# Two layers of graph attention on one core: how s reaches DRAM, where layer two's shift comes from, and when the first tiles of h are made

## The chip, the cores and the metric

The kernel runs on one core of one Trainium2 chip. The metric is the device time of one execution in microseconds, lower is better. TensorE is called PE, VectorE DVE, ScalarE ACT, GpSimd POOL and SyncE SP, as in the profile.

## What is computed

The reference, cut to what matters (N = 4096 rows, D = 128 columns; `adj` is a 4096 x 4096 matrix of int32):

```python
h = jnp.maximum(_layernorm(x), 0.0)
# layer one: four kinds of edges, each with a row of W and a bias
e = einsum('knd,md->knm', h[None] * W[:, None, :], h) + b      # leaky_relu
alpha = where(adj == 1, e[0], ... adj == 4, e[3], -9e15)
x = x + softmax(alpha) @ h
h = jnp.maximum(_layernorm(x), 0.0)
# layer two
h = h @ W1
e = (h @ a1)[:, None] + (h @ a2)[None, :]                      # s and t, leaky_relu
e = where(adj > 0, e, -9e15)
x = x + elu(softmax(e) @ h)
```

`adj` holds 0 and 1, so of layer one's kinds only the first has edges. In the kernel, column 0 of the extended weights `w1x` gives s, column 1 gives t, and the other 128 give h @ W1. If a test on the device finds the data outside what the fast path covers, a flag starts a general path; it does not run here.

## The kernel before

**Layer one** goes over eight chunks c of 512 rows, and in a chunk over 16 steps k, each with two tiles of 128 nodes; a step is a pair p = 16c + k, 128 in all. For each pair PE makes the logits in one of two PSUM tiles `zp` (three float16 products per tile, lines 530 to 532, and four products with the mask, line 534). ACT takes two exponentials of it (`exps`, lines 772 and 773), DVE takes the larger (line 1052) and splits it into two float16 parts (lines 1057 and 1063), and PE multiplies these with h into `accs[c % 2]` (`mix`, lines 559 to 569), three pairs behind the logits. PE may write a `zp` again only when ACT has read it, so PE and ACT are never more than two pairs apart.

**The mask** comes from `adj` in blocks of 512 x 512, two pairs each. SP loads a block (1 MB) into a ring of three, ACT and POOL (DVE in chunk 0) convert half a block each into a ring of four, SP stores the converted block to DRAM (`mask_kept`, 0.5 MB), and layer two reads it back transposed. SP does all of this from one queue in program order: for block b it waits for both conversions, stores block b, then loads block b + 3.

**Between the layers**, the closing of chunk c - 1 is spread over the steps of chunk c on DVE (`close`, L1071 to L1092), then PE transposes u (`turn_u`, L575), ACT evicts it (`keep_uT`, L789), PE multiplies by `w1x` (`project`, L581), and two steps into the next chunk ACT evicts the product (`keep_hW`, L795 and L798) and DVE copies s and t of 512 rows into `st`, 128 partitions x 4 tiles x 2 (`keep_st`, L1097). In chunk c >= 2, ahead of block 3 of the chunk, SP stores s of chunk c - 2 (`store_s`, L354): 512 single float32 numbers, one for each partition and tile. In chunk 2 it stores t of chunk 0 in the same way (L386), then loads it back spread over all partitions (L390), and DVE takes its maximum (`set_top`, L1101): the shift of layer two's exponentials. `load_s` (L363) brings s of a chunk back, spread over all partitions, when layer two needs it.

**Layer two** goes over the same eight chunks: ACT makes relu(s + t) (L860), DVE compares with the transposed mask (`sides`, L1198 and L1199), PE multiplies (L613 to L662). In its chunk 0 what is left of chunks 6 and 7 of layer one is worked in between; its line 902 on ACT and the second half of the products wait for sums that PE makes at step 12 (`late_sums`).

**The start**: SP's queue holds x in eight loads, among them, after the first, three loads of layer one's weights (`w0T`, 512 single numbers; `w0all`, 256 KB; `bias0`, 16 bytes to each partition), then `adj`. DVE does `norm_stats(0)`, `prepare_w0` (L984 on), `norm(0)`, `norm_stats(1)`, `convert(0)`. ACT waits for `w_ready`, takes a square root, loads the table of exponentials, and then makes h of the first four tiles (`make_h(0)`, L752), which PE turns (L501).

## Time and profile before

| | us |
|---|---|
| three runs | 741.63, 742.65, 744.83 |
| median | 742.65 |
| the profiled execution | 749.21 |
| its span, first to last instruction | 747.4 |
| PE busy | 679.5 (91%) |
| DVE busy | 632.6 (85%) |
| ACT busy | 568.2 (76%) |
| POOL busy | 163.5 (22%) |
| mean granted clock of PE | 0.99 |
| layer one, chunks 1 to 7 (80.98 to 489.99) | 409.0 |

How to read it: busy times are unions of recorded instructions; PE's ends are modelled, so that a busy PE is not a PE at its peak. In the tables of stretches each row gives the stretch and its length, then the busy time of each engine with the number of its instructions, the granted clock of PE as a share of full speed, the mean busy share of the 16 DMA engines, and what they moved. A wait has the form engine, tile, line `<-` what released it. `remote` (in the chain, "another core or an unknown queue") is what the profile writes when none of its own records released the engine; this program has one core. `issue` is a gap with nothing to wait for in the records.

### The profile page before, as it was taken

How to read it: one execution, taken by the hardware profiler on the slowest of the kernel's cores; microseconds unless marked ns; L12 is line 12 of the kernel's file. 1: busy time of each engine (PE TensorE's matmuls, PEld its weight loads, DVE VectorE, ACT ScalarE, POOL GpSimd, SP SyncE). 2: the span in 40 equal slices, each digit the busy share in tenths (PEclk: the TensorE clock that was granted, in tenths of full speed). 3: DMA queues.
4: the chain of work that ended last, by engine and by line, in shares of the span. 5: the costliest groups of instructions: out<-in, count | busy, mean ns of one | idle time of the engine just before them, and what ended most of it. 6: DMA issues, size and time to landing. Idle time of an engine off the chain costs nothing.

```text
span 747.4 us, 17164 instructions
## 1 busy us (share of the span) xinstructions
PE 679.5 (91%) x6985; PEld 551.8 (74%) x6985; DVE 632.6 (85%) x990; ACT 568.2 (76%) x738; POOL 163.5 (22%) x126
## 2 busy tenths in 40 slices
PE   0899999959998998999998999989599999999995
PEld 0587877746776776776776776889488888888884
DVE  3699799857997997997997997996798898898883
ACT  3897788847878887887876887885697697697771
POOL 3344224202414513513511720210000000000000
PEclk9999999988999999999999999999999999999998
DMA  7779677599779779878859859917488868877810
GB/s 235 253 242 330 198 235 254 171 24 354 232 105 300 257 123 277 268 160 232 259 180 201 290 171 163 257 11 139 84 201 179 177 152 174 179 156 167 180 37 17
DMA packets 211780, 142.41 MB, mean 191 GB/s; under 512 B 140017, under 2 KB 177137, under 8 KB 211697
## 3 DMA queue, kind: packets, MB, share of 16 engines
q1 hardware_dynamic: 211056, 139.17, 73.7%
q0 software_dynamic: 640, 2.10, 0.8%
q8 instruction: 57, 0.93, 0.5%
q14 instruction: 27, 0.21, 0.1%
HBM read 72.03 MB, written 35.67 MB: 144 GB/s over the span
## 4 chain that ended last, share of the span: by engine, by line
PE 57%; issue 16%; DVE 11%; ACT 11%; another core or an unknown queue 4%; DMA 1%; SPq 0%; POOLq 0%; POOL 0%; DVEq 0%; ACTq 0%
PE zp L662 10%; PE accs L660 10%; PE accs L559 7%; ACT gentle L773 5%; PE zp L534 4%; PE zp L530 4%; PE zp L532 4%; PE zp L531 4%; DVE split L1063 3%; DVE prob L1052 3%; PE accs L562 2%; PE accs L563 2%; PE accs L565 2%; ACT steep L772 2%
## 5 line engine op out<-in xcount | busy, mean ns | idle before, releaser
L772 ACT ACTIVATE steep<-zp,shift,scale 128x1024 f32<-128x1024 f32 x128 | 154.2, 1205 | 93.3 <-PE zp L534 54.7
L662 PE MATMUL zp<-tables,split 128*128 128x258 f16 x784 | 173.0, 272 | 0.0
L660 PE MATMUL accs<-tables,mask 128*128 128x258 f16 x784 | 173.0, 273 | 0.0
L860 ACT ACTIVATE steep<-s_b,st 128x512 bf16<-128x512 f32 x256 | 160.5, 711 | 3.3 <-DVE split L1199 3.2
L460 POOL TENSOR_SCALAR mask<-adj_in 128x1024 bf16<-128x1024 int32 x64 | 123.1, 1930 | 154.9 <-PE zp L534 68.8
L773 ACT ACTIVATE gentle<-zp,shift,slope 128x1024 f32<-128x1024 f32 x128 | 153.7, 1201 | 0.0
L562 PE MATMUL accs<-hcat,split 128*128 128x129 f16 x672 | 120.4, 220 | 17.9 <-DVE split L1063 10.2
L1052 DVE TENSOR_TENSOR prob<-steep,gentle 128x1024 f32<-128x1024 f32 x84 | 109.9, 1308 | 29.3 <-ACT gentle L773 27.8
L534 PEld LDWEIGHTS zp<-far,mask 128*128 128x128 bf16 x1024 | 79.2, 98 | 63.8 <-issue 4.5
L565 PE MATMUL accs<-hcat,split 128*128 128x129 f16 x672 | 120.1, 218 | 2.2 <-issue 2.2
L563 PE MATMUL accs<-hcat,split 128*128 128x128 f16 x672 | 120.4, 222 | 0.0
L1198 DVE TENSOR_TENSOR mask<-steep,adj_in 128x1024 bf16<-128x1024 bf16 x128 | 87.7, 685 | 30.2 <-ACT steep L860 16.3
L1063 DVE TENSOR_TENSOR split<-prob,split 128x1024 f16<-128x1024 f32 x84 | 106.3, 1265 | 0.0
L530 PE MATMUL zp<-gT_hi,hT 128*128 128x512 f16 x256 | 97.7, 382 | 4.2 <-ACT gentle L773 3.7
L534 PE MATMUL zp<-far,mask 128*128 128x128 bf16 x1024 | 99.9, 220 | 1.7 <-issue 1.7
L532 PE MATMUL zp<-gT_hi,hT 128*128 128x512 f16 x256 | 97.8, 382 | 0.0
L531 PE MATMUL zp<-gT_lo,hT 128*128 128x512 f16 x256 | 97.7, 382 | 0.0
L1057 DVE CAST split<-prob 128x1024 f16<-128x1024 f32 x84 | 76.8, 915 | 14.2 <-PE accs L565 9.7
L1199 DVE TENSOR_TENSOR split<-steep,adj_in 128x1024 bf16<-128x1024 bf16 x128 | 87.4, 683 | 0.0
L660 PEld LDWEIGHTS accs<-tables,mask 128*128 128x128 bf16 x784 | 75.8, 97 | 10.7
L662 PEld LDWEIGHTS zp<-tables,split 128*128 128x128 bf16 x784 | 76.2, 97 | 10.0
L562 PEld LDWEIGHTS accs<-hcat,split 128*128 128x128 f16 x672 | 64.5, 96 | 17.0 <-DVE split L1063 13.6
(166 smaller groups left out, 1035.1 us busy)
## 6 DMA issues: line engine op xcount, KB each, us to landing
adj_in<-in_adj_dram SPq DMA_DIRECT2D x64, 1024.0 KB, 7.2
mask_kept<-mask SPq DMA_DIRECT2D x64, 512.0 KB, 3.6
xs<-in_x_dram SPq DMA_DIRECT2D x8, 256.0 KB, 7.9
s_b<-s_kept SPq DMA_DIRECT2D x8, 256.0 KB, 3.8
out_dram<-u POOLq DMA_DIRECT2D x8, 256.0 KB, 3.3
adj_in<-mask_kept SPq DMA_TRANSPOSE x32, 6.5
w0all<-in_L_gnn_W_dram SPq DMA_DIRECT2D x1, 256.0 KB, 4.3
s_b<-t_kept SPq DMA_DIRECT2D x1, 256.0 KB, 9.4
```

The source lines that it names most:

```text
L532: nc.tensor.matmul(dst, hT_lo[:, cols(t)], g_hi, start=False, stop=False, skip_group_check=True)
L534: mm = nc.tensor.matmul(dst[:, cols(j)], mask[:, (p // 2) % MASK_RING, j, cols(t % CB)], far[:, :], start=False, stop=(j == CB - 1), skip_ ...
L562: nc.tensor.matmul(dst, split[:, 0, r, blk], hcat[:, t, 0:TC], start=first, stop=False, skip_group_check=True)
L563: nc.tensor.matmul(dst[:, 0:D], split[:, 0, r, blk], hcat[:, t, TC:TC + D], start=False, stop=False, skip_group_check=True)
L565: mm = nc.tensor.matmul(dst, split[:, 1, r, blk], hcat[:, t, 0:TC], start=False, stop=False, skip_group_check=True)
L660: nc.tensor.matmul(U[j][:, 0:HT], over[:, r, blk], tables[:, 0, t, :], start=False, stop=(t == T - 1), skip_group_check=True)
L662: mm = nc.tensor.matmul(V[j][:, 0:HT], under[:, under_slot(c * K + k), blk], tables[:, 1, t, :], start=False, stop=(t == T - 1), skip_grou ...
L772: nc.scalar.activation(steep[:, r, :], zp[r][:, :], ACT.Exp, bias=shift[:, 8:9], scale=scale0[:, 0:1])
L773: nc.scalar.activation(gentle[:, r, :], zp[r][:, :], ACT.Exp, bias=shift[:, 9:10], scale=slope0[:, :]).then_inc(exped, 1)
L860: ins = nc.scalar.activation(relu[:, n % RELU_RING, i * CW:(i + 1) * CW], s_b[:, c % 2, :], ACT.Relu, bias=st[:, t, 1:2])
L1052: nc.vector.tensor_tensor(to, steep[:, r, :], gentle[:, r, :], ALU.max).then_inc(maxed, 1)
L1063: nc.vector.tensor_tensor(split[:, 1, p % SPLIT_RING, :], prob[:, p % 2, :], split[:, 0, p % SPLIT_RING, :], ALU.subtract).then_inc(p_low, 1)
```

## The change

- `st` (128 x 8 for a chunk) is turned by one PE transpose (`turn_st`) into 8 rows of 128 in a free part of an `accs` tile, ACT copies it to SBUF (`keep_rows`), and SP stores the eight rows of 512 bytes (`st_kept`) in one DMA. The PE step is at k = 5 (after the logits of step 8), ACT's at k = 8, SP's store ahead of block 6 in place of block 3. For the last two chunks the steps are in layer two's chunk 0.
- `load_s` reads 4 runs of 512 bytes for each partition in place of one of 2048, and doesn't wait for `top_made`.
- t of chunk 0 isn't stored and loaded: PE multiplies column 1 of `w1x`, spread to 128 columns, with `uT` (`spread_t`, right ahead of the first `project`), DVE reduces the PSUM tile at the start of chunk 2 (`set_top`), and PE waits for it before it goes on.
- `project`, `mix1_opening` and `late_sums` wait for `rows_kept`.
- The three weight loads of the start go out from ACT's queue. ACT makes h of the first four tiles ahead of `w_ready`, and DVE does `norm_stats(1)` and `norm(0)` ahead of `prepare_w0`.

```diff
--- before.py
+++ after.py
@@ -45,9 +45,10 @@
 TURN_U, KEEP_U, PROJECT, KEEP_HW = 9, 14, 13, 1
-KEEP_ST, STORE_S, SET_TOP, SCALE_ROWS = 2, 3, 8, 9
+KEEP_ST, TURN_ST, KEEP_ROWS, STORE_S, SCALE_ROWS = 2, 5, 8, 6, 9
 FILL, TABLE_HIGH, TABLE_LOW = (10, 11), (12, 13), (14, 15)
 LAST_TURN_U, LAST_PROJECT, LATE_SUMS = 4, 6, 12
+LAST_TURN_ST, LAST_KEEP_ROWS = (2, 10), (5, 13)
 
@@ -143,6 +144,7 @@
         s_col = sb("s_col", [P, T], F32)
+        st_rows = sb("st_rows", [2 * CB, P], F32)
         k_col = [sb(f"k_col{i}", [P, T], F32) for i in range(2)]
@@ -161,8 +163,7 @@
         mask_kept = nc.dram_tensor("mask_kept", [N, N], BF16, kind="Internal").ap()
-        s_kept = nc.dram_tensor("s_kept", [T, P], F32, kind="Internal").ap()
-        t_kept = nc.dram_tensor("t_kept", [CB, P], F32, kind="Internal").ap()
+        st_kept = nc.dram_tensor("st_kept", [C, CB, 2, P], F32, kind="Internal").ap()
 
@@ -202,7 +203,7 @@
         hW_made, hW_kept, st_made = sem("hW_made"), sem("hW_kept"), sem("st_made")
-        s_stored, t_stored, t_landed = sem("s_stored"), sem("t_stored"), sem("t_landed")
+        t_spread, st_turned, rows_kept, s_stored = (sem(s) for s in ("t_spread", "st_turned", "rows_kept", "s_stored"))
         s_landed = [sem(f"s_landed{r}") for r in range(2)]
@@ -350,24 +351,17 @@
             def store_s(c):
-                sp.wait_ge(st_made, c + 1)
-                sp.dma_start(s_kept[slots(c), :].rearrange("t p -> p t"), st[:, slots(c), 0],
-                             allow_slow_non_contiguous=True).then_inc(s_stored, 16)
+                sp.wait_ge(rows_kept, c + 1)
+                sp.dma_start(st_kept[c].rearrange("j i p -> (j i) p"), st_rows[:, :]).then_inc(s_stored, 16)
 
...
                 sp.wait_ge(s_stored, 16 * (c + 1))
-                if c < 2:
-                    sp.wait_ge(top_made, 1)
-                else:
+                if c >= 2:
                     sp.wait_ge(relued, K * (c - 1))
-                sp.dma_start(s_b[:, c % 2, :],
-                             s_kept.rearrange("t p -> (t p)").rearrange("(a n) -> a n", a=1)[:, cols(c, CW)].to_broadcast([P, CW])
-                             ).then_inc(s_landed[c % 2], 16)
+                sp.dma_start(s_b[:, c % 2, :].rearrange("p (j n) -> p j n", n=P),
+                             st_kept[c:c + 1, :, 0, :].to_broadcast([P, CB, P])).then_inc(s_landed[c % 2], 16)
 
             load_x(0)
-            sp.dma_start(w0T[:, :], w0.rearrange("k d -> d k"), allow_slow_non_contiguous=True).then_inc(w0_landed, 16)
-            sp.dma_start(w0all[:, :, :], w0.rearrange("(a k) d -> a k d", a=1).to_broadcast([P, KINDS, D])).then_inc(w0_landed, 16)
-            sp.dma_start(bias0[:, :], b0.rearrange("(a k) -> a k", a=1).to_broadcast([P, KINDS])).then_inc(w0_landed, 16)
             load_x(1)
@@ -382,13 +376,6 @@
                     store_s(c - 2)
-                    if c == 2:
-                        sp.dma_start(t_kept.rearrange("t p -> p t"), st[:, slots(0), 1],
-                                     allow_slow_non_contiguous=True).then_inc(t_stored, 16)
-                if c == 2 and q == STORE_S + 2:
-                    sp.wait_ge(t_stored, 16)
-                    sp.dma_start(s_b[:, 1, :], t_kept.rearrange("t p -> (t p)").rearrange("(a n) -> a n", a=1).to_broadcast([P, CW])
-                                 ).then_inc(t_landed, 16)
                 if c == 4 and q in (5, 6):
@@ -396,9 +383,10 @@
                     load_maskT(b - (BLOCKS - ADJ_RING))
-            store_s(C - 2)
             for g in range(ADJ_RING, C * K // 4):
-                if g == 6:
+                if g == 4:
+                    store_s(C - 2)
+                if g == 7:
                     store_s(C - 1)
@@ -577,9 +565,26 @@
                 pe.wait_ge(uT_kept, c + 1)
+                if c < C - 1:
+                    wait(pe, rows_kept, c)
                 for j in range(CB):
...
                 mm.then_inc(hW_made, 1)
+
+            def spread_t():
+                pe.wait_ge(uT_kept, 1)
+                nc.tensor.matmul(accs[0][:, 0:CW], w1x[:, 1:2].to_broadcast([P, P]), uT[:, :], start=True, stop=True).then_inc(t_spread, 1)
+                pe.wait_ge(top_made, 1)
+
+            def turn_st(c):
+                pe.wait_ge(st_made, c + 1)
+                if c < C - 2:
+                    pe.wait_ge(closing, 10 * (c + 1) + 6)
+                else:
+                    pe.wait_ge(hW_kept, 2 * (c + 1))
+                to = accs[(c + 1) % 2 if c < C - 2 else c % 2]
+                nc.tensor.transpose(to[0:2 * CB, CW:CW + P], st[:, slots(c), :].rearrange("p t i -> p (t i)"),
+                                    ident[:, :]).then_inc(st_turned, 1)
 
@@ -598,7 +603,11 @@
                     turn_u(c - 1)
+                if k == TURN_ST and c >= 2:
+                    turn_st(c - 2)
                 if k == PROJECT and c >= 1:
+                    if c == 1:
+                        spread_t()
                     project(c - 1)
@@ -624,7 +633,7 @@
                         if j == 2:
-                            pe.wait_ge(hW_kept, 2 * C)
+                            pe.wait_ge(rows_kept, C)
                     else:
@@ -665,7 +674,7 @@
                 pe.wait_ge(h1_totaled, 1)
-                pe.wait_ge(hW_kept, 2 * (C - 1))
+                pe.wait_ge(rows_kept, C - 1)
                 nc.tensor.matmul(accs[0][:, 0:D], h1_total[:, 0:1].to_broadcast([P, P]), w1x[:, 2:D + 2],
@@ -682,6 +691,8 @@
                             project(C - 1)
+                        if q in LAST_TURN_ST:
+                            turn_st(C - 2 + LAST_TURN_ST.index(q))
                         if q == LATE_SUMS:
@@ -797,6 +808,12 @@
 
+            def keep_rows(c):
+                act.wait_ge(st_turned, c + 1)
+                wait(act, s_stored, 16 * c)
+                nc.scalar.activation(st_rows[:, :], accs[(c + 1) % 2 if c < C - 2 else c % 2][0:2 * CB, CW:CW + P],
+                                     ACT.Copy).then_inc(rows_kept, 1)
+
             def scale_rows(c):
@@ -810,13 +827,16 @@
 
+            nc.scalar.dma_start(w0all[:, :, :], w0.rearrange("(a k) d -> a k d", a=1).to_broadcast([P, KINDS, D])).then_inc(w0_landed, 16)
+            nc.scalar.dma_start(w0T[:, :], w0.rearrange("k d -> d k"), allow_slow_non_contiguous=True).then_inc(w0_landed, 16)
+            nc.scalar.dma_start(bias0[:, :], b0.rearrange("(a k) -> a k", a=1).to_broadcast([P, KINDS])).then_inc(w0_landed, 16)
             act.wait_ge(consts_set, 5)
             load_table(ACT.Sqrt)
+            make_h(0)
             act.wait_ge(w_ready, 1)
...
             load_table(ACT.Exp)
-            make_h(0)
             keep_turned(0)
@@ -841,6 +861,8 @@
                         keep_hW(c - 2)
+                    if k == KEEP_ROWS:
+                        keep_rows(c - 2)
                     if k == SCALE_ROWS:
@@ -886,6 +908,8 @@
                                 table_high(C - 2, i)
+                        if q in LAST_KEEP_ROWS:
+                            keep_rows(C - 2 + LAST_KEEP_ROWS.index(q))
                         if q == 7:
@@ -1097,8 +1121,8 @@
             def set_top():
-                dve.wait_ge(t_landed, 16)
-                link(nc.vector.tensor_reduce(top[:, :], s_b[:, 1, :], AX.X, ALU.max))
+                dve.wait_ge(t_spread, 1)
+                link(nc.vector.tensor_reduce(top[:, :], accs[0][:, 0:CW], AX.X, ALU.max))
                 link(nc.vector.tensor_scalar(shift[:, 2:3], top[:, :], -1.0, TOP1, ALU.mult, ALU.add))
@@ -1115,11 +1139,11 @@
             norm_stats(0)
+            norm_stats(1)
+            norm(0)
             prepare_w0()
-            norm(0)
-            norm_stats(1)
+            norm(1)
             convert(0)
-            norm(1)
             norm_stats(2)
@@ -1164,11 +1188,11 @@
                         close(c - 1, 4)
+                if p == 2 * K:
+                    set_top()
                 if 2 <= c < C:
...
                         keep_st(c - 2)
-                    if k == SET_TOP and c == 2:
-                        set_top()
                     if k in FILL:
...
                     if k in TABLE_LOW:
```

## Rows read from the trace of the kernel before

**Rows 1.** The page's chain that ended last, by engine.

```profile
PE 57%; issue 16%; DVE 11%; ACT 11%; another core or an unknown queue 4%; DMA 1%; SPq 0%; POOLq 0%; POOL 0%; DVEq 0%; ACTq 0%
```

**Rows 2.** Table of stretches, columns as told above: chunks 1, 2, 3, 6, 7.

```profile
80.98:134.84 53.86, 53.67 (x572) 42.04 (x572) 49.51 (x70) 45.24 (x44) 17.73 (x10) 1.00 0.71 232
134.84:201.15 66.31, 55.54 (x592) 42.74 (x589) 50.75 (x65) 47.11 (x49) 16.21 (x10) 0.92 0.91 196
201.15:259.87 58.72, 54.85 (x592) 42.12 (x592) 52.93 (x66) 46.80 (x49) 21.29 (x10) 1.00 0.80 216
...
376.02:434.73 58.71, 54.91 (x592) 42.17 (x592) 52.94 (x66) 46.81 (x49) 20.68 (x10) 1.00 0.82 216
434.73:489.99 55.26, 53.38 (x596) 42.17 (x597) 50.39 (x66) 44.52 (x47) 8.87 (x6) 1.00 0.87 188
```

**Rows 3.** Waits: who waited for whom, us in total, times, longest us.

```profile
ACT steep L772 <- remote: 38.6, 6, 12.2
...
SPq L354 <- DVE st L1097: 69.1, 7, 10.9
```

**Rows 4.** Timeline of POOL and SyncE's queue in chunk 3: start us, us, what.

```profile
213.01 1.52 POOL L460 TENSOR_SCALAR mask<-adj_in 128x1024 bf16<-128x1024 int32 x1 [5.41 <-issue]
...
215.18 0.36 SPq L354 DMA_DIRECT2D s_kept<-st  x1
...
219.76 7.50 SPq L331 DMA_DIRECT2D adj_in<-in_adj_dram  x1
```

**Rows 5.** DMA packets of the stretches 216:217, then 218:226.5.

```profile
DMA packets 648, 0.12 MB, mean 125 GB/s; under 512 B 528, under 2 KB 648, under 8 KB 648
...
DMA packets 170, 0.18 MB, mean 22 GB/s; under 512 B 15, under 2 KB 145, under 8 KB 170
```

**Rows 6.** Timeline of ScalarE in chunks 2 and 3, with the idle before and its releaser.

```profile
170.76 1.20 ACT L772 ACTIVATE steep<-zp,shift,scale 128x1024 f32<-128x1024 f32 x1 [12.18 <-remote]
...
227.25 1.20 ACT L772 ACTIVATE steep<-zp,shift,scale 128x1024 f32<-128x1024 f32 x1 [5.79 <-remote]
```

**Rows 7.** Table of stretches: steps 5 and 6 of chunk 1, then three parts of chunk 3.

```profile
98.38:105.05 6.67, 6.67 (x71) 5.24 (x69) 6.49 (x14) 5.54 (x6) 0.00 (x0) 1.00 0.72 238
201.15:219.16 18.01, 17.62 (x198) 14.02 (x199) 17.12 (x20) 14.79 (x15) 3.20 (x2) 1.00 0.78 157
...
230.39:259.87 29.48, 28.10 (x304) 21.22 (x301) 29.02 (x34) 26.57 (x30) 18.09 (x8) 1.00 0.85 288
```

**Rows 8.** Timeline of the first 23 us, all engines.

```profile
2.41 0.43 SPq L370 DMA_DIRECT2D bias<-in_L_gnn_b_dram  x1
...
9.91 0.69 DVE L984 TENSOR_REDUCE scale<-w0all 128x4 f32<-128x512 f32 x1 [4.59 <-DMA bias<-in_L_gnn_b_dram]
...
13.61 0.69 DVE L1038 TENSOR_SCALAR mask<-adj_in 128x1024 bf16<-128x1024 int32 x1 [0.58 <-DMA adj_in<-in_adj_dram]
...
13.25 1.65 ACT L752 ACTIVATE tables<-xs,nmr,rstd 128x128 f32<-128x128 f32 x4
...
16.17 0.60 ACT L758 ACTIVATE hT<-accs 128x512 f16<-128x512 f32 x1 [1.26 <-PE accs L501]
...
18.14 0.74 DVE L971 SCALAR_TENSOR_TENSOR gT_lo<-accs,w0n,gT_hi 128x512 f16<-128x512 f32 x1
```

**Rows 9.** Timeline: PE and DVE around the first projection, and the reduction of t.

```profile
136.01 1.11 PE L581 MATMUL accs<-w1x,uT 128*128 128x130 f32 x8
...
138.43 0.69 DVE L1057 CAST split<-prob 128x1024 f16<-128x1024 f32 x1
...
179.29 0.69 DVE L1101 TENSOR_REDUCE top<-s_b 128x1 f32<-128x512 f32 x1 [0.53 <-DMA s_b<-t_kept]
```

**Rows 10.** Timeline: a small eviction of ScalarE, and four transposes of TensorE.

```profile
208.38 0.29 ACT L798 ACTIVATE hWx<-accs 128x130 f32<-128x130 f32 x1
...
478.70 0.60 PE L575 MATMUL accs<-ident,u 128*128 128x128 f32 x4
```

**Rows 11.** Timeline where layer two opens: the last store of s, and ScalarE.

```profile
523.62 0.57 SPq L354 DMA_DIRECT2D s_kept<-st  x1
...
533.77 0.28 ACT L902 ACTIVATE base<-accs 128x128 f32<-128x128 f32 x1 [5.50 <-remote]
```


## The prediction, as it was put on record

> **What bounds the kernel now.** I read the page first: its chain is PE for 57%, then "issue", then DVE and ACT with 11% each, and 4% that no record explains, "another core or an unknown queue" [rows 1]. So PE with DVE and ACT close behind sets the pace, and the odd item is the 4%. Next the table by chunk, because the change works on single places of each chunk. Chunk 1 takes 53.86 us with PE busy all the time and DVE for 49.51. Chunk 2 takes 66.31, chunks 3 to 6 take 434.73 - 201.15 = 233.58 us, 58.40 each, chunk 7 takes 55.26 [rows 2]. The work of PE is the same in all (53.4 to 55.5 busy); what chunk 1 lacks is the store of s. The waits then name the loss: ACT stood before its first exponential 38.6 us in six waits that nothing of the records released, the longest 12.2 [rows 3]. One is in chunk 2 (12.18), one in chunk 3 (5.79) [rows 6]; that makes one for each chunk from 2 to 7, and chunk 1 has none.
>
> What stands right ahead of each is the store of s. In chunk 3 SP issues it at 215.18, the next block's load at 219.76 hangs in the queue for 7.50 us [rows 4]. In the one us from 216 the DMA engines work off 528 packets under 512 bytes, the 512 numbers of s and 16 semaphores; in the 8.5 us from 218 they move 0.18 MB, 22 GB/s, where the chunk as a whole has 216 [rows 5, 2]. Chunk 2 stores s and t, 1024 numbers, and its idle is twice that of chunk 3, 12.18 against 5.79 [rows 6]. A dose and its response: I take the single numbers written to DRAM as the cause; they leave the memory busy long after their packets, and every later transfer, instruction fetches too, waits behind them.
>
> **The change part by part.** The sum is made against the profiled execution, 749.2 us (span 747.4 and 1.8 around it), 6.6 above the median of the runs, 742.65; I take the same difference off the median.
>
> *Store of s as rows, chunks 3 to 6.* 512 numbers become 8 runs of 512 bytes, so the dead time goes. What is next late is the ordinary pace of chunk 3. Its first five steps took 18.01 us, its last nine 29.48, both free of the stall, and chunk 1's steps 5 and 6 took 6.67 [rows 7]: 18.01 + 6.67 + 29.48 = 54.2, and I take 54.4, against 58.40: 4.0 for each, **-16.0**. It can't be over 5.8 each, the idle itself (-23.2). It is at least 1.1 each (-4.4), if DVE needs beside its 52.93 busy us the 4.35 idle ones that it has in chunk 1 (53.86 - 49.51) [rows 2]: 57.3. I stay near the first since DVE was busy for 29.02 of the last 29.48 us [rows 7], so it can run almost without gaps.
>
> By the Trainium skill's DMA: Bandwidth & Descriptors, Specifications, transfers under 512 B are done as read-modify-write. The trace agrees as far as the packets under 512 B stand ahead of the dead time [rows 5]. The new rows have exactly 512 B, the limit: by the rule read as "below" the sum is this one, and if 512 B counted still as short it would be that of the second rival.
>
> *Chunk 7*, 55.26 us and lighter in DVE (50.39), loses a stall too: a little less than the others, **-3.3** (0.5 to 4.6).
>
> *Chunk 2* has two stores, both gone, and the load of t: 12.18 us of idle less a part caught up, **-11.8** (11 to 12.2).
>
> *The shift from one product.* `spread_t` puts PE behind DVE once: after the product PE waits for `top_made` with `project`, and with them logits 33 and all that follows, queued behind. DVE comes to `set_top` after pair 32's larger and its cast, which ends at 138.43 + 0.69 = 139.1; the reduction (0.69) and two short ones end some 1.1 later, 140.2. PE started its projection at 136.01 [rows 9]. So PE stands 4.2 us, the product of 512 columns inside that time. A gap of 5.79 us of ACT cost chunk 3 4.0 to 5.0 of its time by the above; at that share (0.7 to 0.9) **+3.7** (2.9 to 4.3).
>
> *The turned rows, eight times.* An ACT copy of 128 columns like the 0.29 of a 128x130 one, a transpose like a quarter of 0.60 us [rows 10]. If both lay on the path: 8 x 0.44 = 3.5; if neither, 0, as both engines wait at other places. **+1.6**. A gain is excluded, since nothing goes from these engines. SP's wait moves ahead of block 6, where it waits for ACT's copy right after ACT's conversion of block 6, which SP needs anyway. The old wait was long, 69.1 us in seven, but the store went at 215.18, 0.65 after POOL's conversion that SP needed too ended (213.01 + 1.52) [rows 3, 4]: moving it gains under 1 us and I count nothing. `load_s` in 512-byte runs stays at 256 KB, beside other work.
>
> *Opening of layer two.* The last store is at 523.62, and ACT stands 5.50 us until 533.77 before the copy of the sums, again with no releaser [rows 11]. Its relu pieces for chunk 1, and DVE and PE behind them, follow. The store is a row store now and comes later: **-3.8** (0, if PE turns out to have been late by itself, to 5.5).
>
> *The start.* DVE stood 4.59 us for the bias, which landed at 9.9; ACT evicted the first turned tiles at 16.17, and the low part of g, for which the logits wait, started at 18.14 [rows 8]. Now `make_h(0)` and its transposes are done before the weights. Even with the bias at 9.9 ACT is through with root and table by 13.25, where it now only begins `make_h(0)` [rows 8], and can evict then, 2.9 earlier. The three weight loads leave SP's queue, so x and `adj` are issued some 1.4 us sooner (three issues of 0.43 to 0.50), and block 0, for which DVE waited until 13.61, lands near 12.2. DVE's row is then convert 0 (0.7), statistics of group 2 (1.3), low part of h (0.7), low part of g: starts near 14.9 against 18.14. **-3.4**; -1.9 if the block lands no sooner, -5 if the bias lands at 8 and the block at 11. Loading the weights from ACT costs ACT 1.4 us at a time when it waits for DVE anyway.
>
> The Trainium skill has a rule against more than this: by DMA: Bandwidth & Descriptors, Issuing engines are not separate DMA queues, DMAs from several engines run on the same 16 and only the time to initiate is saved. The bias took from its issue at 2.41 until 9.9 [rows 8]. By the rule it would land near 9.2 and the start gives -3.1; if a queue of its own lets it past the x and `adj` packets, up to -5.
>
> The sum: -3.4 - 11.8 + 3.7 - 16.0 - 3.3 - 3.8 + 1.6 = **-33.0**, that is 716.2 for the profiled execution and 742.65 - 33.0 = **709.7** for the median. Layer two's steady part, 568 us on, isn't touched.
>
> **The rivals.** *DVE takes over.* With the stall gone chunks 3 to 6 need 57.3 instead of 54.4 (+11.6), chunk 7 50.39 + 4.35 = 54.7 instead of 52.0 (+2.7): 709.7 + 14.3 = **724.0**. For it: DVE's 52.93 of 58.7. Against it: 29.02 of 29.48 [rows 7].
>
> *The dead time stays*, because eight rows are still short writes, or the idle comes from something else in that place. Then chunks 3 to 7 and the opening keep theirs, chunk 2 loses one of two (6.2): -3.4 - 6.2 + 3.7 + 1.6 = -4.3, **738.4**. Against it is that chunk 2's double store has double the idle, and chunk 1 has none.
>
> *SP is held at block 6* (the slower side). `store_s` stands ahead of the store of block 6 and the load of block 9. The rows come by DVE, PE, ACT in series; if PE's transpose comes late, ACT stands with its exponentials behind it, and SP with the `adj` ring. A block lost in each of six chunks costs 6 x 7.3 (58.4 / 8) = 43.8: **753.5**. It decides from 33 / 6 = 5.5 us for each chunk. Against it: PE and ACT are at most two pairs apart, and everything that the transpose waits for is three steps old.
>
> **How the numbers follow.** Forecast 0.70, DVE takes over 0.17, dead time stays 0.09, SP held 0.04. The likeliest has 709.7 with its own range of 702 to 717. The range for 8 in 10 reaches down to 700 (all good ends together: -5 - 12.2 + 2.9 - 23.2 - 4.6 - 5.5 = -47.6, or 695, which is too much to meet at once) and up to 724, the first rival: 700 to 724. A measurement here tells some 0.5%, 3.7 us, from no change. Faster by more than that: forecast, first rival and half of the second, 0.92; within 0.5%: 0.04; slower: 0.04.
>
> **What would show it.** Chunks 3 to 6 at 54 to 55 us in the table of stretches, with no ACT wait on `remote` over 2 us; no 8 us of near-empty DMA after the store; a store of 8 packets; one PE gap of about 4 us right before the first projection; the first exponential near 19 instead of 22.6; the opening's wait gone. Wrong would be: a stall of 5 us after block 6's store (dead time stays), or chunks at 57 with DVE without gaps (first rival), or long waits of SP before `st_kept` with POOL and ACT waiting for `adj` (third). If the start gains more than 5 us I have misjudged the transfers there.

## The result, and the profile after

Predicted were 709.7 us (700 to 724), with 0.92 on faster. The changed kernel takes **720.65 us** (median of 4, 718.49 to 721.41), the kernel before beside it 743.74 (median of 4, 741.63 to 745.27): a ratio of 0.9687, 95% interval 0.9652 to 0.9722. So it is faster, and inside the range, but by 23.1 us (22.0 from the 742.65 that the sum started from) where the forecast had 33.0. It also lies above the 702 to 717 that the forecast gave to its own case; the range reached to 724 for the sake of the first rival.

The page of after: span, the busy time of each engine, and the chain that ended last by engine, answering to [rows 1].

```profile
span 718.6 us, 17210 instructions
...
PE 677.0 (94%) x6995; PEld 552.9 (77%) x6995; DVE 628.1 (87%) x990; ACT 571.4 (80%) x746; POOL 172.4 (24%) x126
...
PE 65%; issue 13%; DVE 13%; ACT 7%; DMA 1%; POOL 0%; POOLq 0%; DVEq 0%; ACTq 0%
```

The 4% for "another core or an unknown queue" are gone from the chain, and PE has 65% of it instead of 57%. The waits of after (who waited for whom: us in total, times, longest), answering to [rows 3]:

```profile
ACT steep L783 <- PE zp L522: 69.6, 93, 6.4
...
PE accs L571 <- DVE shift L1127: 3.1, 1, 3.1
...
ACT base L926 <- PE accs L678: 1.1, 1, 1.1
```

No wait on `remote` is left among them; ACT's longest before an exponential is now 6.4 us, on PE, and it occurs once. The last line answers to [rows 11]: the opening's 5.50 us are 1.1. The table of stretches by chunk, columns as in [rows 2], chunks 2, 3, 6 and 7 (4 and 5 are like 3), ends with chunk 7's last exponential:

```profile
132.18:192.25 60.07, 56.36 (x595) 43.26 (x592) 50.00 (x65) 47.26 (x50) 20.33 (x10) 0.97 0.65 212
192.25:247.36 55.11, 54.08 (x593) 42.16 (x593) 51.98 (x66) 47.27 (x51) 21.95 (x10) 1.00 0.70 230
...
357.57:412.15 54.58, 54.08 (x593) 42.19 (x593) 52.18 (x66) 47.28 (x50) 20.59 (x10) 1.00 0.71 232
412.15:463.26 51.11, 50.72 (x559) 39.97 (x560) 47.59 (x64) 42.70 (x46) 9.42 (x6) 1.00 0.77 203
```

Chunks 3 to 6 are at 54.6 to 55.1 where [rows 2] had 58.7, as forecast (54 to 55). PE is busy 54.08 of them: it sets the pace now. Chunk 2 is the odd one, 5 us above the others.

### The profile page after: what moved, and what is told of

It reads as the page before. It is cut to its first block, busy times and chain, and to the rows that moved or that the text cites. A ratio compares the mean times of both kernels' runs of the same rounds, so it can differ in the third digit from the quotient of the medians.

```text
span 718.6 us, 17210 instructions
## 1 busy us (share of the span) xinstructions
PE 677.0 (94%) x6995; PEld 552.9 (77%) x6995; DVE 628.1 (87%) x990; ACT 571.4 (80%) x746; POOL 172.4 (24%) x126
## 4 chain that ended last, share of the span: by engine, by line
PE 65%; issue 13%; DVE 13%; ACT 7%; DMA 1%; POOL 0%; POOLq 0%; DVEq 0%; ACTq 0%
PE accs L669 11%; PE zp L671 11%; PE accs L547 8%; PE zp L522 5%; PE zp L518 5%; PE zp L519 5%; PE zp L520 5%; DVE split L1087 3%; PE accs L550 3%; PE accs L551 3%; PE accs L553 3%; DVE prob L1076 3%; ACT gentle L784 3%; PE zp L658 2%; PE accs L644 1%
## 5 line engine op out<-in xcount | busy, mean ns | idle before, releaser
L1081 DVE CAST split<-prob 128x1024 f16<-128x1024 f32 x84 | 73.9, 880 | 1.0
```

## The experiments

All ratios are against the kernel before, run on the same chip in the same rounds. **My theory A** was that the single numbers of s and t, written to DRAM as neighbours, caused all the dead time, and that the missing 10 us come from the base: the profiled execution had longer stalls than a usual one. **The rival B** was that the gain was complete and new waits gave part of it back, above all the one behind `spread_t`.

### The kernel before, profiled again

The kernel is the one before, unchanged.

> The kernel before, unchanged, profiled a second time. The profiled execution of before was 749.2 us, 6 to 7 over the median of its runs, and I took that difference as one of profiling, the same for both kernels. The profiled execution of the changed kernel (720.34) lies at its own median (720.65). Theory A: the stalls behind the single-number stores differ from execution to execution; then this profile has a span near 742 to 744 and the sum of ScalarE's waits on remote is some 5 to 7 us under the 44.1 (38.6 + 5.5) of the first profile. Theory B: profiling costs before 6 us and the changed kernel nothing: this profile is again near 749, with the same stalls.

Measured: 741.95 us, ratio 1.0023 (1.0005 to 1.0042), span 739.6. The profiled execution that I worked from had a span of 747.4. The waits of this second profile:

```profile
ACT steep L772 <- remote: 33.8, 6, 11.1
...
ACT base L902 <- remote: 3.6, 1, 3.6
```

Its table of stretches, chunks 2, 3 and 7:

```profile
133.37:198.98 65.61, 56.20 (x592) 43.01 (x589) 50.78 (x65) 47.11 (x49) 16.98 (x10) 0.92 0.87 198
198.98:256.62 57.64, 54.75 (x592) 42.16 (x592) 52.93 (x66) 46.81 (x50) 21.27 (x10) 1.00 0.80 220
...
428.96:481.80 52.84, 51.18 (x558) 39.85 (x559) 48.09 (x64) 42.32 (x45) 8.87 (x6) 1.00 0.91 197
```

The stalls stand in the same places but are shorter: 33.8 + 3.6 = 37.4 us, against 38.6 + 5.50 = 44.1 in [rows 3, 11]. Chunks 3 to 6 take 229.98 us (198.98 to 428.96) instead of 233.58. The span differs by 7.8 us, the stalls by 6.7. So the 6.6 us by which the profiled execution lay above the median were mostly such dead time, and dead time is what the change removes. Of the 7.8, 1.5 us lie ahead of the first exponential (22.64 against 21.18), as the bias came 1.5 us sooner (DVE goes on at 8.44, in [rows 8] at 9.91). A is right on the base.

### The row store alone

The store of s becomes rows; t keeps its own store of 512 single numbers (one in all, in chunk 2), its load and `set_top` at step 8; the start is that of before.

```diff
-                sp.dma_start(s_kept[slots(c), :].rearrange("t p -> p t"), st[:, slots(c), 0], ...)
+                sp.dma_start(st_kept[c].rearrange("j i p -> (j i) p"), st_rows[:, :]).then_inc(s_stored, 16)
     # kept as before: the store of t, its load into s_b, set_top() at k == 8 of chunk 2
     # not there: spread_t(), the new start
```

> Only the store of s as turned rows (with its later place and the loads in 512-byte runs); t, the start and the orders are those of before. My theory, the single numbers cause the dead time: the stalls of chunks 3 to 7 and of the opening are gone, these chunks take 55.1 (as in the changed kernel), chunk 2 keeps one dead time of about 10 us for t alone, with about 5.8 us of idle on ScalarE in place of 12.2; in all 22 to 26 us under the first profile of before, 16 to 20 under its median: about 724 to 727. The rival, that the idle comes from something else in the place: chunks 3 to 7 stay at 58 and the time stays within 3 us of 743.

Measured: 717.36 us, ratio 0.9681 (0.966 to 0.9702), span 715.7. Its waits on `remote`:

```profile
ACT steep L796 <- remote: 4.4, 1, 4.4
```

Its table of stretches, chunks 2 and 3:

```profile
134.21:190.93 56.72, 54.38 (x593) 41.98 (x590) 50.30 (x65) 47.02 (x50) 19.07 (x10) 1.00 0.83 229
190.93:245.51 54.58, 54.08 (x593) 42.18 (x593) 52.18 (x66) 47.25 (x50) 21.12 (x10) 1.00 0.73 232
```

Five of the six stalls before an exponential are gone; the one that stays is in the chunk whose numbers are still stored singly. The row store alone gives the whole gain of the change (0.9681 beside 0.9687): what the new start brings (first exponential at 19.92 in after and 21.49 here), the product takes away. I had expected 724 to 727, a gain of 16 to 20 us over the median of before, and it is 24.0. That sum was too small where the stalls are: chunks 3 to 6 take 54.58 each and not 55.1, and the stall that stays is 4.4 us and not 5.8. Chunk 2 takes 56.72 here and 60.07 in after: replacing t's way by the product costs 3.35 us more than it saves there. B is right on that place. (One pair later, below, the product gives 55.05, 1.67 better than t's store: what loses is its place.)

### The changed kernel, with its single numbers put back

The changed kernel, plus a store ahead of block 3 of chunks 2 to 7 that nobody reads: the 512 numbers of s, as before stored them.

```diff
+                if c >= 2 and q == 3:
+                    sp.wait_ge(st_made, c - 1)
+                    sp.dma_start(extra[slots(c - 2), :].rearrange("t p -> p t"), st[:, slots(c - 2), 0], ...)
```

> The changed kernel with the store of 512 single numbers of s put back beside the rows, ahead of block 3 of chunks 2 to 7, into a DRAM tensor that nobody reads (extra work; the output is the same). The cause alone, without its use: if the single numbers do it, chunks 2 to 7 each get a stretch of 8 to 10 us with DMA under 25 GB/s and 3.5 to 5 us more length: 720.65 + 6 x 3.7 = about 743, 738 to 748. If the dead time came from the waits or the order of SyncE's queue, the time stays within 3 us of 721.

Measured: 733.82 us, ratio 0.9899 (0.9879 to 0.992), 13.2 us above the changed kernel's 720.65 (15.0 above its second measurement, 718.79; by the ratios, which allow for the different chips, 16). In the waits the one that had vanished is back:

```profile
ACT steep L790 <- remote: 26.7, 6, 5.0
```

The timeline of SP in chunk 3 has the store at 209.13:

```profile
209.13 0.36 SPq L381 DMA_DIRECT2D extra<-st  x1
```

And the stretches of 2.5 us around and behind it (last three columns: PE's clock, the DMA's busy share, GB/s):

```profile
209.10:211.60 2.50, 2.50 (x34) 2.01 (x33) 2.42 (x4) 1.68 (x3) 0.00 (x0) 1.00 0.81 134
211.60:214.10 2.50, 2.50 (x35) 2.03 (x34) 1.85 (x4) 2.50 (x3) 0.00 (x0) 1.00 1.70 20
214.10:216.60 2.50, 2.50 (x25) 1.79 (x23) 2.35 (x7) 1.31 (x2) 0.00 (x0) 1.00 1.08 16
216.60:219.10 2.50, 2.50 (x22) 1.94 (x21) 2.50 (x7) 0.00 (x0) 0.00 (x0) 1.00 0.53 18
```

20, 16 and 18 GB/s for 7.5 us, as the 22 GB/s of [rows 5], and ACT stands idle in the last of them. Chunks 2 to 7 are together 14.0 us longer than in after, 2.3 each. The stalls, back in all six chunks, show that these numbers cause the dead time; their price is below what I expected, because the steps after a stall are faster (2.18 us for the second one in all six chunks) and return part of it. The time is also below the range of the expectation, 738 to 748.

### The dose doubled

Both s and t as single numbers in every chunk, 2 x 512.

```diff
+                    for i in range(2):
+                        sp.dma_start(extra[i, slots(c - 2), :].rearrange("t p -> p t"), st[:, slots(c - 2), i], ...)
```

> As extra_numbers with t too: two stores of 512 single numbers one behind the other, the dose of chunk 2 of before, in each of chunks 2 to 7. Dead time in proportion: 16 to 18 us each; since some 4.5 us of it stay hidden by the adj ring, the idle grows from about 4 to 11 or 12, as in chunk 2 of before: 6 x 10 = 60 us over the changed kernel, ratio 1.04 to 1.06. If the second store overlaps the first: 0.99 to 1.00.

Measured: 784.28 us, ratio 1.057 (1.0522 to 1.0617), 63.6 us above the changed kernel, where the single dose had 13.2. Its waits on `remote`:

```profile
ACT steep L791 <- remote: 57.4, 7, 13.7
...
DVE split L1089 <- remote: 8.6, 1, 8.6
```

Two stretches of its chunk 3:

```profile
227.00:229.50 2.50, 0.55 (x2) 0.00 (x0) 0.05 (x1) 0.00 (x0) 0.00 (x0) 1.00 1.89 19
...
232.00:234.50 2.50, 0.00 (x0) 0.00 (x0) 0.00 (x0) 0.00 (x0) 0.00 (x0) 0.61 0.90 14
```

No engine works at all in the second. I read it so: the first 512 numbers are largely covered by work already supplied, the second 512 fall on the path, and the granted clock goes down with PE's idleness. The lengths in [rows 2] fit: chunk 2, with two stores, takes 66.31 us at a mean granted clock of 0.92, chunk 3, with one, 58.72 at 1.00, where a chunk without them takes 54.6 to 55.1. So a second store is dearer than a first. How much of that is the clock and how much the covered part, no run separates.

### A quarter, the same number far apart, and short runs

Three kernels vary the store of the experiment before last. The quarter writes 128 single neighbours a chunk; the second writes 512 single numbers, each 512 B from the next; the third 128 runs of 32 B, side by side.

```diff
     # quarter: one slot of four
+    sp.dma_start(extra[(c - 2) * CB:(c - 2) * CB + 1, :].rearrange("t p -> p t"), st[:, (c - 2) * CB:(c - 2) * CB + 1, 0], ...)
     # far: extra is [T, P, P], a number every 512 B
+    sp.dma_start(extra[slots(c - 2), :, 0].rearrange("t p -> p t"), st[:, slots(c - 2), 0], ...)
     # short runs: extra is [C, P, 2 * CB], 32 B for each partition
+    sp.dma_start(extra[c - 2], st[:, slots(c - 2), :].rearrange("p t i -> p (t i)"))
```

> The changed kernel with an extra store of 128 single numbers (one tile of s, neighbours in DRAM 4 bytes apart) ahead of block 3 of chunks 2 to 7, into a tensor nobody reads. 512 of them made DMA nearly idle for 8 to 9 us and cost the six chunks together 13.9 us. If the dead time goes with the number of writes, some 16 ns each: 2 us here, less than the slack of the ring, so nothing on the path: ratio to before within 0.003 of the changed kernel's 0.968. Rival, the dead time is a fixed price of any such store: same stretch of 8 us and ratio 0.985 to 0.992.

> As extra_numbers, 512 single numbers, but each 512 bytes from the next in DRAM instead of 4. Theory A, writes into the same short piece of memory wait for each other: the dead time is gone or under 3 us, ratio 0.966 to 0.972. Theory B, each write under some size is slow whatever lies beside it: dead time of 8 to 9 us again, ratio 0.985 to 0.992.

> As extra_numbers, but the same partitions write 128 runs of 32 bytes (s and t of the chunk, as they lie in st), 4 KB in one piece of DRAM. Runs far under 512 bytes, without any turning. If the price goes with the number of writes into the same neighbourhood: about 2 us dead, ratio 0.966 to 0.972, and the turning by TensorE would not have been needed for speed. If runs under 512 bytes are slow by their bytes or by the line: up to 8 us dead, ratio 0.98 to 0.99.

Measured: the quarter 718.88 us (ratio 0.9677, 0.9647 to 0.9708), far apart 718.78 (0.9668, 0.9633 to 0.9703), short runs 717.53 (0.9657, 0.9625 to 0.969). None is clearly slower or faster than the changed kernel (0.9687 and 0.9682). The stores of chunk 3 are at 207.13, 206.90 and 205.79; these stretches begin 2.5 us behind each, as the second one of `extra_numbers` does. Of the quarter:

```profile
209.60:212.10 2.50, 2.50 (x35) 2.03 (x33) 1.85 (x4) 2.50 (x3) 0.00 (x0) 1.00 1.29 75
212.10:214.60 2.50, 2.50 (x25) 1.79 (x23) 2.35 (x7) 1.70 (x3) 0.00 (x0) 1.00 0.76 41
```

The same of the numbers far apart:

```profile
209.40:211.90 2.50, 2.50 (x35) 2.03 (x34) 1.85 (x4) 2.50 (x3) 0.00 (x0) 1.00 1.05 266
211.90:214.40 2.50, 2.50 (x26) 1.79 (x24) 2.35 (x7) 1.70 (x3) 0.00 (x0) 1.00 0.99 359
```

And of the short runs:

```profile
208.30:210.80 2.50, 2.50 (x35) 2.02 (x34) 1.85 (x4) 2.50 (x3) 0.00 (x0) 1.00 1.02 286
210.80:213.30 2.50, 2.50 (x26) 1.79 (x23) 2.35 (x7) 1.70 (x3) 0.00 (x0) 1.00 1.06 372
```

The number of writes is the same in the second as in `extra_numbers`, 512 of 4 B (528 packets under 512 B in the first 2.5 us of both), and behind them the DMA engines move 266 and 359 GB/s instead of 20 and 16. So it isn't the shortness of a write: it is single numbers right beside each other. At what distance between 4 and 512 B the price ends, no run tells. 128 runs of 32 B, far under 512 B, cost nothing that can be seen; 128 neighbours of 4 B leave 75 GB/s where these leave 286. So the neighbours of the quarter do slow the DMA (75 and 41 GB/s), but the work at hand covers it.

### The projection one pair later

The changed kernel, with the product at its place and the projection, with its wait for `top_made`, one pair behind it in chunk 1.

```diff
-                if k == PROJECT and c >= 1:
-                    if c == 1:
-                        spread_t()
-                    project(c - 1)
+                if k == PROJECT and c == 1:
+                    spread_t()
+                if k == (PROJECT + 1 if c == 1 else PROJECT) and c >= 1:
+                    if c == 1:
+                        pe.wait_ge(top_made, 1)
+                    project(c - 1)
```

> The changed kernel, but the wait for top_made and the first projection come one pair later on TensorE (after logits 33 and mix 30), and the product for t stays where it is. In the changed kernel the step from exponential 32 to 33 takes 9.63 us against 4.06 before, and in it TensorE's first products after the gap of 3.07 run at half clock. My theory: vector engine's set_top ends some 1 us after mix 30 could, so the gap shrinks to under 1 us and the clock stays at 1.00: 4.5 to 5.5 us gained, 715 to 716.5, chunk 2 at 54.5 to 55.5. The rival: the wait only moves, ScalarE's eviction of the projection waits in turn, and under 2 us are gained.

Measured: **713.28 us**, ratio 0.9624 (0.9604 to 0.9644), 7.4 us below the changed kernel (5.5 below its second measurement; by the ratios 4.3 to 4.7), and the fastest version of this study. I had expected 715 to 716.5. Its chunk 2 in the table of stretches:

```profile
132.08:187.13 55.05, 54.94 (x595) 42.34 (x592) 50.21 (x65) 47.33 (x50) 20.23 (x10) 1.00 0.71 231
```

55.05 instead of 60.07: the step from the first to the second exponential of the chunk takes 4.03 us and not 9.63. What the place cost in after, its timeline shows (start, us, engine, line, operation, idle before and its releaser):

```profile
133.35 1.07 PE L576 MATMUL accs<-uT,w1x 128*128 128x512 f32 x2
...
135.77 0.69 DVE L1081 CAST split<-prob 128x1024 f16<-128x1024 f32 x1
136.38 0.68 DVE L1125 TENSOR_REDUCE top<-accs 128x1 f32<-128x512 f32 x1
...
137.49 2.10 PE L571 MATMUL accs<-w1x,uT 128*128 128x130 f32 x8 [3.07 <-DVE shift L1127]
...
141.81 1.21 ACT L783 ACTIVATE steep<-zp,shift,scale 128x1024 f32<-128x1024 f32 x1 [6.39 <-PE zp L522]
```

Three stretches of after over the same place, columns as above:

```profile
134.30:137.40 3.10, 0.12 (x1) 0.00 (x0) 2.82 (x6) 1.12 (x2) 0.00 (x0) 0.92 0.42 147
137.40:140.50 3.10, 3.01 (x11) 2.29 (x12) 0.04 (x1) 0.00 (x0) 0.00 (x0) 0.53 0.99 303
140.50:143.50 3.00, 3.00 (x39) 2.40 (x38) 0.00 (x0) 1.69 (x2) 1.05 (x1) 1.00 0.28 105
```

PE stood 3.07 us behind DVE. The projection starts 4.14 us behind the product's start (133.35 to 137.49, 1.07 of it the product), which is the 4.2 of the forecast. But for the next 3.1 us its granted clock was 0.53, its 1.2 GHz level: the projection took 2.10 us here and 1.11 in before [rows 9]. ACT waited 6.39. From the projection's start to the second tile of logits PE took 3.25 us, and 1.82 in before: 1.43 more. The delay of 4.14 and these 1.43 are the 5.6 by which the step is longer than the 4.06 of before. One pair later the gap and the slow stretch are gone, 4.5 us; the product's own 1.1 stay (the second step of the chunk takes 4.23 us there, 3.11 in after).

### The start, its two parts apart

Two kernels undo one part of the new start each: the weights back on SP's queue, with the new order; and the old order (h scaled behind the weights' preparation), with the weights on ACT's queue.

```diff
     # weights back on SP's queue
-            nc.scalar.dma_start(w0all[:, :, :], ...); nc.scalar.dma_start(w0T[:, :], ...); nc.scalar.dma_start(bias0[:, :], ...)
             load_x(0)
+            sp.dma_start(w0T[:, :], ...); sp.dma_start(w0all[:, :, :], ...); sp.dma_start(bias0[:, :], ...)
     # old order, DVE (and make_h(0) behind the root on ACT)
             norm_stats(0)
-            norm_stats(1)
-            norm(0)
             prepare_w0()
+            norm(0)
+            norm_stats(1)
```

> The changed kernel with the three weight loads back on SyncE's queue behind the first load of x; the new order on ScalarE and VectorE stays. In the changed kernel the first tiles of x land at 7.0 us in place of 4.0, the bias at 8.2 in place of 8.4 to 9.9. Theory A: ScalarE's queue does not bring the weights sooner by itself, it only delays x; then the first exponential comes at 19 to 20.5, level with the changed kernel or up to 1 us earlier. Theory B: the separate queue is what gains; then it is back at 21 to 22.5.

> The changed kernel with the old order of the start (h of the first tiles after the weights' preparation on ScalarE, preparation right after the first statistics on VectorE), weights on ScalarE's queue. Theory A (the order is what gains): first exponential at 21 to 22.5, 1.5 to 2.5 us worse than the changed kernel. Theory B (the queue is what gains): at 19 to 20.5.

> The changed kernel, unchanged, as the common ground for the two start variants on one chip, and a second profile. Seen so far: first exponential at 19.92 us, chunk 2 60.07 us, ratio to before 0.969. If the length of the stalls of before is what made my sum too large, the span here stays within 1.5 us of 718.6 and its chunk lengths within 0.6, since it has no such stalls.

Measured: weights on SP 720.58 us, ratio 0.9698 (0.967 to 0.9727); old order 722.17, 0.9709 (0.9674 to 0.9743); the changed kernel beside them 718.79, 0.9682 (0.966 to 0.9704). The intervals overlap, so only the profiles tell them apart. The first exponential comes at 20.93 and 21.43 us, and at 19.36 with both parts (19.92 in the first profile). Before had 22.64 and, profiled again, 21.18. The 20.93 lies between the ranges of both theories, the 21.43 in that of the order. Against the second profile of before neither part alone gains clearly (0.25 us sooner and 0.25 later), against the first 1.7 and 1.2; as two profiles of one kernel differ by up to 1.5 us here, what a part alone is worth isn't shown. What holds each up can be read. The timeline of after has:

```profile
7.01 0.87 DVE L972 BATCH_NORM_STATS2 stat<-xs 128x6 f32<-128x128 f32 x4 [7.01 <-DMA xs<-in_x_dram]
...
19.92 1.21 ACT L783 ACTIVATE steep<-zp,shift,scale 128x1024 f32<-128x1024 f32 x1 [3.07 <-PE zp L522]
```

The timeline of the kernel with the weights on SP has:

```profile
10.28 0.87 DVE L972 BATCH_NORM_STATS2 stat<-xs 128x6 f32<-128x128 f32 x4 [4.99 <-DMA xs<-in_x_dram]
```

In after the first tile of x lands at 7.0, with the weights on SP at 4.0: the weights on ACT's queue got in ahead of x (in the first 4.5 us their packets took 28% of the DMA engines' time, those of SP's queue 9%). With the weights on SP the second group of x lands at 10.28, and the new order has it ahead of the preparation. With the old order and the weights on ACT, x lands at 7.14 and the preparation, at 8.68, stands ahead of its norm. So each part alone has a delay that it doesn't have with the other.

### Both repairs together

The projection later as above, the weights on SP, and DVE's order statistics 0, norm 0, preparation, statistics 1.

> A version meant to be better: the late projection, the weights on SyncE's queue, ScalarE's new order, and on VectorE statistics 0, norm 0, preparation, statistics 1. With x at 4.0 and the bias at 8.4 to 9.9, the first turned tiles can be evicted 3.3 us after the bias, 11.7 to 13.2 against 13.44. Expected: 0 to 1.5 us under the late projection alone (0.9624 of before): ratio 0.960 to 0.963. Rival: VectorE then comes to block 0 and the statistics of group 2 later, and the start is no better or 1 us worse.

Measured: 715.52 us, ratio 0.9634 (0.9606 to 0.9662). The first exponential is at 20.68, no sooner than in the changed kernel. It doesn't beat the later projection alone, so the rival of this expectation holds; the norm of group 1 now stands ahead of the conversion of block 0 and waits 1.55 us for POOL (the conversion starts at 13.80, in after at 12.13).

## Why the prediction was right, and where it wasn't

**The number.** 720.65 is inside 700 to 724 and outside the 702 to 717 of the forecast's own case. The upper end was set by the rival that DVE takes over, which didn't happen. So the mechanism was right, and that the time fell inside the range was partly luck.

**What bounds.** Right: the single numbers of s and t caused the dead time, and it came back when they came back. The wording was too wide, though. I took "single numbers written to DRAM"; it is numbers written as neighbours, since as many numbers 512 B apart left nothing behind.

**The base: the step that cost most.** "I take the same difference off the median." The terms were sized by stalls of one profiled execution, 44.1 us of them, which itself lay 6.6 above the median. The second profile had 37.4. Against the first execution the span fell by 28.8 us (747.4 to 718.6), only 4.2 short of my 33.0 (1.9 of them the shift, 1.4 chunk 7, 0.7 the start, 0.7 chunks 3 to 6 with the turned rows, less 0.5 at the opening). Against the second, which is the usual one, it fell by 21.0. So about 7 of the 10 to 11 us of my error are this step: the excess of 6.6 us stands in the profile of before alone, the changed kernel's profiled execution (720.34) lies at its median, and so it can't be carried over. A stretch that has the excess over the median in it must be scaled down first: with 37.4 / 44.1 = 0.85 on the stall terms (11.8 + 16.0 + 3.3 + 3.8 = 34.9) I would have had 5.2 less.

**Chunks 3 to 6, -16.0.** Measured -13.7 against the first profile (233.58 to 219.90), -10.1 against the second. A part of the step was mis-sized: I took the last nine steps, 29.48 us [rows 7], for free of the stall. The same nine take 30.43 in after. I read it as work that queues up behind a stall and is then caught up on, which is missing without one: one step is 2.18 us behind a stall and 3.11 without. 18.01 + 6.67 + 30.43 = 55.1, which is what after shows.

**Chunk 2, -11.8, and the shift, +3.7.** Both chunks' difference is 66.31 - 60.07 = 6.2. With the stall's 11.8 taken as gone, the product and the wait behind it cost 5.6, as the step has it too (9.63 for 4.06). The delay was forecast right, 4.14 measured for 4.2. Its price was not: I took 0.7 to 0.9 of it, nothing of it was caught up in the step, and 1.43 came on top, because the granted clock fell to 0.53 for 3.1 us; I had not allowed for a slower PE. That a wait for DVE stands on PE's path was right; one pair later the wait is free, and the product costs its 1.1. Nor did I weigh what t's own store costs once the others are gone: chunk 2 with it takes 56.72, and the product's kernel 60.07, so this part was a loss of 3.35.

**Chunk 7, -3.3.** -1.95 against the first profile and -1.7 against the second, counted to the last exponential. It's inside the 0.5 to 4.6.

**The turned rows, +1.6, and moving the store.** Chunks 3 to 6 take 54.58 in the row store's kernel, turned rows included, with PE busy for 54.08. Their own price can't be told from that pace; none is visible beyond it. SP was not held at block 6: no slower side. The 2.5 us of near-empty DMA after the store are SP waiting for its next conversion, and behind them it moved 221 and 314 GB/s. The stretches of after in chunk 3, its store of 8 rows at 223.47:

```profile
223.50:226.00 2.50, 2.50 (x31) 1.79 (x29) 0.80 (x2) 2.50 (x3) 2.41 (x3) 1.00 0.01 2
226.00:228.50 2.50, 2.50 (x24) 2.25 (x23) 2.23 (x2) 2.50 (x5) 2.50 (x2) 1.00 0.73 221
228.50:231.00 2.50, 2.50 (x35) 2.02 (x34) 2.50 (x6) 2.27 (x3) 0.13 (x1) 1.00 0.99 314
```

**The opening, -3.8.** The wait went as said, 5.50 to 1.1. All that lies behind the last exponential of chunk 7 is 4.3 us shorter against the first profile, 2.5 against the second.

**The start, -3.4.** -2.7 against the first profile (22.64 to 19.92), -1.3 against the second (21.18). Right in kind; what I missed is that x itself lands 3 us later behind the weights, 7.0 instead of 4.0.

**The page's rules.** The Trainium skill's DMA: Bandwidth & Descriptors, Specifications, has transfers under 512 B done as read-modify-write. As a price by length alone the runs don't bear that out: 128 runs of 32 B a chunk cost nothing, nor did 512 single numbers 512 B apart, and 512 neighbours of 4 B cost 13 us in all. Whether the neighbours pay for a read-modify-write, no run here shows. With the Trainium skill's rule in the same page, Issuing engines are not separate DMA queues, the trace agrees: the weights' own issuer didn't bring a way of their own, x landed 3.0 us later behind them.

**The rivals.** DVE didn't take over: chunks 3 to 6 needed 54.6 to 55.1, not 57.3. The 724.0 of that rival lies nearer to the 720.65 than my 709.7 did, but for another reason. The dead time is gone, SP was not held.

**What stays open.** Why the same stalls last 44.1 us in one execution and 37.4 in another. And what exactly ACT waited for: the records only say `remote`. In chunk 3 of before it wasn't PE, nor the mask. The last product of the logits that the exponential of 227.25 reads was done at 222.2:

```profile
221.83 0.39 PE L534 MATMUL zp<-far,mask 128*128 128x128 bf16 x4
```

I had written that instruction fetches wait behind the same writes. In the traces the instruction packets of 16 KB take about 1 us. Over 2 us are six of them in all runs, and all six come 1.3 to 7.2 us behind a store of neighbours: 3.03 and 3.77 us in before and 2.82 and 3.85 in its second profile, all four where layer two opens, 3.12 in `extra_double`, 3.41 in `extra_quarter`. So such packets can be slow there, but none of them lies in one of ACT's six waits in chunks 2 to 7 of before: as the cause of those it isn't shown. Chunks 3 to 6 of the changed kernel take 54.58 or 55.10 us, a difference that lies in one step (3.81 or 4.33), where `rows_only` has 54.58 in all four; no run here tells why.

## What to carry to other kernels

Look for stores whose single elements lie side by side in DRAM while they come from different partitions: give each partition a run of its own, or keep the numbers apart (512 B here), before turning them on PE; runs of 32 B and of 512 B did equally well here. Before a profiled execution's waits are taken off a median, see by how much that execution lies above it and whether the excess is in those very waits. A wait of PE is priced with what comes behind it, since its clock fell too; one pair of work between the product and its use took the wait and the slow clock away.

## What the runs showed of the hardware that I had not expected

- 512 writes of 4 B, 4 B apart in DRAM, left the DMA engines at 16 to 20 GB/s for 7.5 us. The same 512, each 512 B from the next, left them at 266 to 359 GB/s; 128 runs of 32 B side by side, at 286 to 372.
- The price isn't proportional: a quarter of the dose cost nothing that can be measured, the whole 13 to 16 us over six chunks, the double one 64.
- After a gap of 3.07 us PE ran at a granted clock of 0.53 for 3.1 us, where it had 1.00 after; in the same place without the gap no slower stretch stands.
- Instruction packets of 16 KB, about 1 us each, took 2.8 to 3.9 us in six places of the fourteen profiles, all of them 1.3 to 7.2 us behind a store of neighbours.
